# A graph network kernel: node work of two attention passes moved into the passes, and look-ups that share a PSUM bank

## The chip, the cores and the metric

One core of a Trainium2 chip (trn2) runs the whole kernel in one launch. The metric is the time of one execution on the device in microseconds (us); the kernel before is given as the median of three runs. Engines: PE (TensorE), DVE (VectorE), ACT (ScalarE), POOL (GpSimd), SP (SyncE, used here to issue DMAs). Each works through its own instructions in order and waits on semaphores.

## The reference, cut

6250 nodes (49 tiles of 128) with 128 features, 100,000 edges sorted by destination. Four layers, each followed by a residual and a layer norm:

```python
x = _layernorm(x + _L0_gnn_ref(...))   # two graph convolutions (c1, c2), then Wfc
x = _layernorm(x + _L1_gnn_ref(...))   # attention, 8 heads (gat)
x = _layernorm(x + _L2_gnn_ref(...))   # typed attention, 8 heads, 8 types (hgt)
x = _layernorm(x + _L3_gnn_ref(...))   # products of both ends of an edge (l3)

# L1, per node after the edges:   e = leaky(scores_u[src] + scores_v[dst])
probs = ex / s[dst];  out = segment_sum(xh[src] * probs, dst) @ W_ff + b_ff
# L2:   e = (q[dst] * kt[edge_type, src]).sum(-1) * relation_pri * scale
agg = segment_sum(a * vt[edge_type, src], dst)
out = _decomp(agg, node_type, w_comp_a, w_basis_a) + node_feat @ loop_weight + bias
return relu(out)          # _decomp: weights of a node's type, a sum of 4 bases
```

## The kernel before

**Stages.** `new_stage()` begins each; no engine starts one before all have ended the one before. In order: load, degree and sorting of edges (0 to 1279 us of the trace); "b" (first products, table `t0`); passes c1 and c2; a decode stage of index tables; pass gat; stage n3; pass hgt; stage n4; pass l3; final stage n5.

**Passes.** The edges stand in 832 chunks of 128. A half is 8 chunks, a pass has 104 halves, a window is 8 halves (13 windows, `WINDOWS, WH, LAG = 13, 8, 12`). POOL gathers table rows for a half with 8 indirect DMAs (`gathers`, L783) into a ring of 4 buffers (`RING`); SP reloads spilled rows and loads rows of low index parts; ACT writes the landed rows to `spill`.

**`attention_pass`** runs for gat (`head_last`, node features under head-last order) and for hgt. Per half: PE looks up the values of the destination nodes by products with a transposed one-hot (`look_up`, L1861: two groups z of four chunks; in hgt group z goes to bank z, in gat both groups share a bank that alternates between halves by `n_b`). DVE makes the scores (`score`: in gat a reduction and sums, L2094 to L2102; in hgt product L2107 with the gathered rows for z = 0, 1, then reduction L2111 for both). Per window of scores, a scan gives the maximum per destination (`scan_on`, `carry_on`, `scan_back`, `carry_back`, `shift`, with PE's transposes), ACT takes the exponentials (L1794). Twelve halves later (`LAG`) the messages are made (`messages`, L2007), PE adds them per node by products (`weigh`, L819 and L822) and DVE adds those to `acc_att` (`add_up`, L831). After the last gather twelve halves are left; they stand unrolled behind the loop. `windows()` unrolls two windows and loops over the rest.

**Node work.** The sums in `acc_att` are finished in a stage of their own, seven tiles at a time in seven groups. n3, after gat: `attention_out` divides by the sum of exponentials (L2184 to L2187), transposes, product with `W_ff`, residual (L2249, L2250), norm (L863 to L875, root on POOL L885), then transposes of the new x (L903), typed products for k, q, v (L2317, `typed`), and the rows of table `t3`. n4, after hgt: `attention_out`, transposes, products with the four "a" bases (`typed`, `sum_parts` L2472, `base` L2592), loop weight (`loop`), relu and residual (L2485, L2486), norm, transposes, hidden rows `U_T`, rows of `VDE` (L2571, seven additions L2502), `W_T` product, y and z (L2505 to L2512), stores by SP (L2442 to L2444) from one buffer `rows5`.

c2 already has its node work inside the pass: a class `SecondNodes` with steps `vector_step`, `scalar_step`, `tensor_step` for the node tile whose edges are all added, ordered by three counters (raised by PE, lowered by ACT, stepped by DVE), and a tail for the last four tiles.

**Helpers.** `need` waits unless the value is zero or less; `settle` is a no-op; `Chain` makes a DVE instruction wait for the one before it; `underway(t)` tells whether tile t is handled in the loop.

## Time and profile before

| | |
|---|---|
| median of 3 runs | 7802.79 us (7798.22 to 7804.0) |
| the profiled execution's own time | 7791.54 us |
| its span in the profile | 7789.7 us |
| mean granted clock of TensorE | 0.764 of full |
| busy, share of the span | PE 65%, DVE 60%, ACT 42%, POOL 63% |
| gathers L783, 3328 in four passes | 3267.9 us busy, 982 ns each |
| gat pass, n3 | 3577 to 4760, 4760 to 5157 us |
| hgt pass, n4 | 5157 to 6326, 6326 to 6609 us |

How to read it: the shares average over stages with different limits, so each stage is looked at by itself (busy time by stretch), then what its engines waited for (waits: line, releaser, total, times, longest), then single instructions (timeline: start, duration, engine, line, operation, count, and in brackets the idle time before and what ended it). A timeline row with x7 folds seven instructions. SPq and PEq are the queues of those engines. Groups by line give count, busy us, mean ns, then idle time. Granted clock is in shares of 2.4 GHz; 0.5 is 1.2 GHz.

### The profile page before, as it was taken

The numbers are of one execution on the slowest core, as the hardware profiler recorded it, in microseconds if no ns is written. First come the engines' busy times: TensorE is split into PE (matmuls) and PEld (weight loads), VectorE is DVE, ScalarE is ACT, GpSimd is POOL, SyncE is SP. The second block draws the span as 40 slices with busy tenths as digits, with TensorE's granted clock in tenths as the row PEclk, the third lists the DMA queues.
The fourth block names the chain that finished last, engine by engine and source line by source line (L and its number), as shares of the span: only waits on it lengthen the run. The fifth ranks groups of instructions, "written<-read, shape, count | busy, mean of one in ns | idle before, by whom it ended". The sixth has DMA issues, their size and how long they took to land. (4 is left out here: it accounts for less than half of the span.)

```text
span 7789.7 us, 118192 instructions
## 1 busy us (share of the span) xinstructions
PE 5048.5 (65%) x26286; PEld 3799.8 (49%) x26287; DVE 4680.7 (60%) x12672; ACT 3283.6 (42%) x7820; POOL 4932.4 (63%) x4975
## 2 busy tenths in 40 slices
PE   6777775666666777772555557865666565777674
PEld 4556554444454555551444444435555543555453
DVE  7666664555554677874445544435666566566566
ACT  0222221444444455540444434435666641655553
POOL 0677775777776777774777770037777700777774
PEclk5665666888887888885666668977777777999997
DMA  0222221222223222233666672457777822666665
GB/s 27 59 53 55 54 53 48 53 55 55 55 55 47 53 55 54 55 52 87 180 182 178 182 164 85 144 169 220 231 228 228 218 70 81 207 201 200 201 199 140
DMA packets 818177, 921.29 MB, mean 118 GB/s; under 512 B 120930, under 2 KB 657002, under 8 KB 817706
## 3 DMA queue, kind: packets, MB, share of 16 engines
q0 software_dynamic: 198144, 441.54, 23.2%
q1 hardware_dynamic: 403498, 368.52, 16.0%
q10 hardware_dynamic: 216320, 109.07, 4.8%
q14 instruction: 166, 1.36, 0.1%
q8 instruction: 49, 0.80, 0.0%
HBM read 724.85 MB, written 193.87 MB: 118 GB/s over the span
## 5 line engine op out<-in xcount | busy, mean ns | idle before, releaser
L783 POOL DMA_INDIRECT arena<-t,stage_idx x3328 | 3267.9, 982 | 1250.4 <-issue 992.8
L822 PE MATMUL ps<-arena 128*128 128x128 f32 (+2 forms) x8320 | 1805.7, 378 | 780.2 <-DMA arena<-t,stage_idx 643.3
L822 PEld LDWEIGHTS ps<-arena 128*128 128x128 f32 x8320 | 1589.6, 259 | 1046.9 <-issue 946.9
L831 DVE TENSOR_TENSOR arena<-arena,ps 128x512 f32 (+2 forms) x1040 | 834.6, 803 | 741.1 <-PE ps L822 667.7
L739 POOL DMA_INDIRECT d_rec<-arena x784 | 781.6, 997 | 440.1 <-issue 241.4
L2664 POOL DMA_INDIRECT arena<-t,stage_idx x832 | 832.2, 1000 | 296.4 <-issue 226.4
L819 PE MATMUL ps<-int_tmp 128*128 128x512 bf16 (+1 forms) x1664 | 555.6, 402 | 629.4 <-DVE arena L831 353.4
L1861 PE MATMUL ps<-arena 128*128 x2496 | 386.5, 291 | 581.0 <-DVE arena L2087 320.0
L1263 PE MATMUL ps<-arena 128*128 128x416 f16 x3328 | 712.2, 364 | 0.0
L1195 ACT ACTIVATE arena<-arena 128x128 f16<-128x128 f16 x1664 | 662.2, 480 | 6.9
L1861 PEld LDWEIGHTS ps<-arena 128*128 128x128 f32 (+1 forms) x2496 | 340.8, 201 | 638.0 <-issue 616.2
L819 PEld LDWEIGHTS ps<-int_tmp 128*128 128x128 bf16 x1664 | 152.3, 112 | 753.0 <-DVE arena L831 425.8
L1766 ACT ACTIVATE arena<-iota_row,stage_lw 128x128 f32<-128x128 f32 x1664 | 508.7, 388 | 6.8
L1220 DVE TENSOR_SCALAR arena<-iota_row,stage_lw 128x128 f32<-128x128 f32 x1664 | 475.3, 365 | 54.4 <-DVE stage_lw L1212 50.1
L885 POOL TENSOR_TENSOR small<-small,neg_half 128x7 f32<-128x7 f32 x21 | 32.1, 1527 | 715.8 <-DVEq L870 715.8
L700 PE MATMUL ps<-arena 128*128 128x49 f32 x1568 | 323.1, 387 | 248.4 <-DVE arena L591 248.0
L700 PEld LDWEIGHTS ps<-arena 128*128 128x128 f32 x1568 | 316.3, 306 | 286.9 <-issue 229.6
L2697 ACT ACTIVATE arena<-iota_row,small 128x128 f32<-128x128 f32 x832 | 254.5, 388 | 457.3 <-PE ps L822 457.2
L1263 PEld LDWEIGHTS ps<-arena 128*128 128x128 f16 x3328 | 314.8, 108 | 214.2 <-issue 55.3
L2761 DVE TENSOR_TENSOR arena<-ps,arena 128x512 f32<-128x512 f32 x208 | 143.7, 691 | 440.8 <-DMA arena<-t,stage_idx 361.0
L2107 DVE TENSOR_TENSOR arena<-ps,arena 128x512 f32<-128x512 f32 x208 | 135.5, 687 | 310.9 <-DMA arena<-t,stage_idx 268.7
L1231 DVE TENSOR_SCALAR arena<-arena 128x832 f16<-128x832 f16 x832 | 312.7, 436 | 0.0
(445 smaller groups left out, 8257.3 us busy)
## 6 DMA issues: line engine op xcount, KB each, us to landing
spill<-arena ACTq DMA_DIRECT2D x208, 512.0 KB
arena<-spill SPq DMA_DIRECT2D x208, 512.0 KB
arena<-t,stage_idx POOLq DMA_INDIRECT x4160
arena<-d_loT SPq DMA_DIRECT2D x208, 256.0 KB
arena<-s_loT SPq DMA_DIRECT2D x104, 512.0 KB, 4.7
arena<-key_d SPq DMA_DIRECT2D x98, 512.0 KB
t<-arena SPq DMA_DIRECT2D x98, 512.0 KB, 2.9
d_rec<-arena POOLq DMA_INDIRECT x784
```

Source lines behind the costliest of these rows:

```text
L700: last = nc.tensor.matmul(pick_bank(b)[:, i * NT:(i + 1) * NT], at_loT[:, b, i * EC:(i + 1) * EC], run, start=True, stop=True)
L739: pool.indirect_dma_start(out=d_rec[:, :], out_offset=bass.IndirectOffsetOnAxis(ap=row[:, 8 * b + i:8 * b + i + 1], axis=0), in_=recs_st[: ...
L783: pool.indirect_dma_start(out=rows[r][:, i, :], out_offset=None, in_=table, in_offset=bass.IndirectOffsetOnAxis(ap=stage_idx[:, 8 * r + i: ...
L819: nc.tensor.matmul(half[:, :, 0:self.width], zeros16[:, 0:P], self.blank, start=True, stop=False, skip_group_check=True)
L822: return nc.tensor.matmul(self.banks[i // 4][:, bass.ds(self.slot[i], self.width)], weights, rows, start=False, stop=False, skip_group_che ...
L831: nc.vector.tensor_tensor(at, at, got, ALU.add).then_inc(self.added, 1)
L1195: last = nc.scalar.activation(at_r[:, b, a, j], far[:, b, j], ACT.Relu, bias=place_st[:, b, 2 + 2 * a, j:j + 1], scale=place_st[:, b, 3 + ...
L1220: one_hot = nc.vector.tensor_scalar(at[:, s, :], iota_row[:, :], lw_st[:, s, 0:1], lw_st[:, s, 1:2], ALU.is_equal, ALU.mult)
L1263: nc.tensor.matmul(place_bank(a, z), at_r[:, b, a, j], at_q[:, b, j, z * Q_W:(z + 1) * Q_W], start=False, stop=False, skip_group_check=True)
L1766: last = nc.scalar.activation(at[:, b, i], iota_row[:, :], ACT.Abs, bias=minus_lo[:, 8 * b + i:8 * b + i + 1])
L1861: last = nc.tensor.matmul(looked_up(b, z)[:, (i - 4 * z) * tab_w:(i - 4 * z + 1) * tab_w], hot_T[:, b, i * P:(i + 1) * P], source[:, bass. ...
L2664: pool.indirect_dma_start(out=rows[:, i, :], out_offset=None, in_=t4, in_offset=bass.IndirectOffsetOnAxis(ap=stage_idx[:, i:i + 1], axis=0 ...
```

## The change

1. Stage b: a group's seven stores of `t0` are issued by SP (4) and ACT (3).
2. The decode stage is gone. Its steps stand in c2's vector tail and tensor tail, its two stores at the end of c2's SP work.
3. `ThirdNodes` inside gat: from window 3 on, a node tile is finished every two halves: division, added `b_ff`, transpose, product with `W_ff`, residual, norm, written to `x_cur`. The root is ACT's Sqrt with a correction step on DVE. n3 keeps a copy of x, the transposes, the typed products and the rows.
4. `FourthNodes` inside hgt: division, four copies scaled by the node's coefficients (ACT), four transposes, loop weight, bias row and four basis products summed in PSUM, relu and residual, norm. n4 keeps the copy, transposes, hidden rows, `VDE` rows, y, z and the stores.
5. Both groups of look-ups share bank 0. In hgt the second group is looked up after DVE's product of the first, and behind one weighing in PE's order; DVE takes product 0, reduction 0, product 1, reduction 1.
6. `windows()` unrolls four windows.
7. The last group's output stores are issued by SP (4) and ACT (3).

In the diff the numbers of `FourthNodes` are steps of a tile: on DVE 0 is `divided`, 3 `added_up`, 5 `normalized`; on ACT 0 copies x, 1 makes the scaled copies, 2 copies their transposes, 4 is Sqrt; on PE 0 transposes x, 1 the scaled copies, 2 is the six products. `node_step` is the last thing in a half on PE, ACT and DVE. `ThirdNodes` takes one step every two halves.

```diff
 def looked_up(n_b, z):
-    o_ps = n_b * 512 + z * 4 * tab_w if gat else z * 512
+    o_ps = z * 4 * tab_w if gat else 0
...
-    body(0)
-    body(1)
-    with eng.Fori(2, WINDOWS) as w:
+    for w in range(4):
+        body(w)
+    with eng.Fori(4, WINDOWS) as w:
         body(w)
+nodes = Nodes(sums, exp_ps)
+def node_step(of, eng, w, j):
+    of(eng, 4 * w - nodes.FIRST_HALF // 2 + j // 2, j % 2)
+def node_step_behind(of, eng, j):
+    if j >= 3:
+        of(eng, 4 * WINDOWS - nodes.FIRST_HALF // 2 + (j - 3) // 2, (j - 3) % 2)
...
 def look_up(n, b):
-    tiles = tile_numbers(pe, d_tile, 8 * n)
+    look_up.tiles = tile_numbers(pe, d_tile, 8 * n)
     pe.wait_ge(oT_hot, n + 1)
+    looked(n, b, 0)
+    if gat:
+        looked(n, b, 1)
+def looked(n, b, z):
     source = tab_parts if gat else tab
-    for z in range(2):
-        need(pe, scored, 2 * n - 2 if gat else 2 * n + z - 1)
+    need(pe, v_s, 2 * n - 1 if gat else 2 * n + z)
...
         if live(lv):
             weigh(WH * lv + lj, b, 0)
+        if not gat:
+            looked(n, b, 1)
...
+        node_step(nodes.tensor, pe, w, j)
...
     nc.vector.tensor_tensor(tiled(prod[:, z, :]), tiled(looked_up(b, z)), got[:, :, 0:D], ALU.mult).then_inc(v_s, 1)
-for z in range(2):
     dve.wait_ge(v_s, 2 * n + z + 1)
...
+class FourthNodes:
+    FIRST_HALF, TAIL, STEPS = 24, 2 * DONE, 6
...
+    def vector(self, dve, m, b):
+        at = ((5, m - 2), (3, m - 1)) if b else ((0, m),)
+        self.vector_step(dve, 2 * m + b, [(h, t, 1) for h, t in at if underway(t)])
+    def vector_step(self, dve, s, todo):
+        need(dve, self.raised, self.before(s, self.NO_RAISE))
+        need(dve, self.lowered, self.before(s + 1, self.NO_LOWER))
...
+        dve.sem_inc(self.stepped, 1)
+    def added_up(self, dve, t, w):
+        step(nc.vector.scalar_tensor_tensor(r, self.product_bank(w), 0.0, of_tiles(x_cur, t, w), ALU.max, ALU.add))
...
+    def scalar(self, act, m, b):
+        at = ((1, m),) if b else ((4, m - 2), (2, m - 1), (0, m))
...
+            elif h == 1:
+                nc.scalar.activation(x2T, self.features_bank(w), ACT.Copy)
+                for i in range(w):
+                    for q in range(NB):
+                        last = nc.scalar.activation(As[:, (NB * i + q) * D:(NB * i + q + 1) * D], A[:, D * i:D * (i + 1)], ACT.Copy,
+                                                    scale=node_c[:, bass.ds(4 * NB * (t + i) + 3 * NB + q, 1)])
...
+            else:
+                last = nc.scalar.activation(self.bufs[w][10], self.bufs[w][9], ACT.Sqrt)
+    def tensor(self, pe, m, b):
+        at = ((1, m),) if b else ((2, m - 1), (0, m))
+    def tensor_step(self, pe, s, todo):
+        need(pe, self.stepped, self.before(s + 1, self.NO_STEP))
+        need(pe, self.lowered, self.before(s + 1, self.NO_LOWER))
...
-    for i, number in enumerate(numbers(sp, GT * k, GT)):
+    for i, number in enumerate(numbers(sp, GT * k, BY_SP)):
...
-attention_pass("gat", d_src, t2, D + H, 0, v_tab, 3 * H, True)
+attention_pass("gat", d_src, t2, D + H, 0, v_tab, 3 * H, True, ThirdNodes)
...
-attention_pass("hgt", d_typed, t3, 2 * D, D, q_tab, D, False)
+attention_pass("hgt", d_typed, t3, 2 * D, D, q_tab, D, False, FourthNodes)
```

## Rows read from the trace of the kernel before

**Rows 1.** busy by stretch: PE, PEld, DVE, ACT, POOL, PEclk, DMA share
```profile
2600.00:3400.00 800.00, 596.21 (x3414) 441.01 (x3412) 632.64 (x2317) 407.08 (x1244) 609.88 (x625) 0.84 0.22 54
...
3720.00:4640.00 920.00, 493.48 (x2726) 414.60 (x2726) 474.25 (x1132) 380.69 (x1045) 703.39 (x711) 0.65 0.67 180
...
4760.00:5157.00 397.00, 342.97 (x980) 159.96 (x980) 178.66 (x604) 175.95 (x315) 18.57 (x8) 0.97 0.37 130
...
5200.00:6200.00 1000.00, 599.56 (x3556) 537.53 (x3556) 610.46 (x1120) 597.25 (x1246) 763.88 (x776) 0.76 0.77 225
...
6326.00:6609.00 283.00, 183.54 (x665) 104.80 (x665) 189.75 (x402) 61.80 (x98) 10.39 (x7) 0.79 0.17 57
```

**Rows 2.** waits of POOL in hgt (us in total, times, longest)
```profile
POOL arena L783 <- issue: 244.4, 802, 0.3
```

**Rows 3.** waits of POOL in gat
```profile
POOL arena L783 <- issue: 250.5, 822, 0.3
...
POOL arena L783 <- DVE stage_idx L769: 11.6, 4, 10.7
```

**Rows 4.** waits of DVE in ten windows of hgt
```profile
DVE arena L2107 <- DMA arena<-t,stage_idx: 149.0, 47, 5.6
...
DVE arena L2107 <- PE ps L1861: 31.8, 25, 2.1
```

**Rows 5.** waits of DVE in eleven windows of gat
```profile
DVE arena L2094 <- DMA arena<-t,stage_idx: 211.2, 64, 6.9
```

**Rows 6.** timeline of DVE, look-ups late (start, duration, engine, line)
```profile
5863.95 0.69 DVE L2107 TENSOR_TENSOR arena<-ps,arena 128x512 f32<-128x512 f32 x1 [2.06 <-PE ps L1861]
...
5865.66 0.69 DVE L2107 TENSOR_TENSOR arena<-ps,arena 128x512 f32<-128x512 f32 x1 [1.02 <-PE ps L1861]
```

**Rows 7.** timeline of PE in hgt, look-ups and one weighing
```profile
5804.19 3.77 PE L1861 MATMUL ps<-arena 128*128 x16 [3.85 <-ACT arena L1758]
...
5841.31 1.17 PE L822 MATMUL ps<-arena 128*128 128x136 f32 x8
...
5844.40 2.05 PE L1861 MATMUL ps<-arena 128*128 x16 [0.35 <-DVE arena L2111]
```

**Rows 8.** timeline of DVE in c2, a node step
```profile
3392.80 0.16 DVE L1444 RECIPROCAL arena<-arena 128x1 f32<-128x1 f32 x1
...
3393.70 0.35 DVE L1449 TENSOR_SCALAR arena<-x_cur,arena 128x128 f32 x1 [0.16 <-DVE arena L1447]
...
3397.01 0.29 DVE L1438 TENSOR_TENSOR arena<-ps,x_cur 128x128 f32<-128x128 f32 x1 [0.16 <-DVE arena L1434]
...
3397.95 0.15 DVE L1434 TENSOR_SCALAR arena<-arena 128x1 f32<-128x1 f32 x1
```

**Rows 9.** groups of ACT by line, a table load
```profile
L1794 ACT ACT_TABLE_LOAD x1 | 1.3, 1283 | 22.2 <-DMA arena<-t,stage_idx 22.2
```

**Rows 10.** timeline of DVE, the last landing of hgt
```profile
6248.23 1.29 DVE L2107 TENSOR_TENSOR arena<-ps,arena 128x512 f32<-128x512 f32 x2 [8.92 <-DMA arena<-t,stage_idx]
```

**Rows 11.** timeline of DVE, last group of n4, next stage
```profile
6585.10 0.69 DVE L2502 TENSOR_TENSOR arena<-ps,bias_sb 128x512 f32<-128x512 f32 x1 [9.60 <-PE ps L2571]
...
6596.09 1.09 DVE L2507 TENSOR_TENSOR arena<-arena 128x896 f32<-128x896 f32 x1
...
6608.57 0.17 DVE L2742 COPY stage_idx<-s_dst 128x8 int32<-128x8 int32 x1 [7.90 <-PEq L107]
```

**Rows 12.** timeline, first typed product of n3
```profile
4778.53 7.26 PE L2317 MATMUL ps<-arena 128*128 128x512 f32 x12 [1.01 <-ACT arena L2357]
```

**Rows 13.** timeline of DVE, start of the decode stage and of gat
```profile
3562.75 0.21 DVE L1565 TENSOR_SCALAR small<-ps 128x49 f32<-128x49 f32 x1 [5.58 <-PEq L107]
...
3576.86 0.18 DVE L772 COPY stage_idx<-d_src 128x24 int32<-128x24 int32 x1 [4.02 <-PEq L107]
```

**Rows 14.** timeline of SP's queue, stores of t0
```profile
1317.60 15.77 SPq L980 DMA_DIRECT2D t<-arena  x19
```

**Rows 15.** timeline of SP's queue, the last store
```profile
7786.89 0.34 SPq L2833 DMA_DIRECT2D out<-x_cur  x1
```

More of the change, by code:

```diff
@@ L988, in _ @@
                 sp.wait_ge(lo_out, 32)
[L989 removed]
+                sp.wait_ge(t0_out, 16 * NG * BY_SP)
             @block.gpsimd
@@ L996, in _, with table_out_rest @@
             def _(act):
+                def table_out_rest(act, k):
+                    act.wait_ge(xw_rdy, k + 1)
+                    for i, number in enumerate(numbers(act, GT * k + BY_SP, GT - BY_SP)):
+                        act.dma_start(t0[bass.ds(P * number, P), :], acc_gcn[:, bass.ds(GC * k + D * (BY_SP + i), D)]).then_inc(t0_rest, 16)
                 act.wait_ge(order_up, 1)
@@ L1607, in attention_pass @@
+        def attention_pass(which, idx, table, width, keep, tab, tab_w, head_last, Nodes):
             new_stage()
@@ L2396, in rows @@
                         if more and p == 5:
-                            sums_T(k + 1)
-                        if more and p == PIECES - 2:
+                            features(k + 1)
+                        if more and p == 9:
                             features_T(k + 1)
@@ L2513, in turn @@
                     assert step.n == ROWS_V, step.n
-                ahead(dve, first, turn)
+                turns(dve, NG, turn)
             @block.tensor
             def _(pe):
-                def add_row(name, b):
-                    for i in range(GT):
-                        last = nc.tensor.matmul(ps[:, b * 512 + i * D:b * 512 + (i + 1) * D], ones[0:1, :], bias[name][0:1, :], start=False, stop=True, skip_group_check=True)
-                    return last
-                def start(k):
-                    pe.wait_ge(a_rdy, k + 1)
-                    transposes(A, 0).then_inc(t_ps, 1)
-                    pe.wait_ge(t_sb, 2 * k + 1)
-                    pe.wait_ge(xs_in, k + 1)
-                    transposes(xs, 0).then_inc(t_ps, 1)
@@ L2531, in typed @@
-                def typed(k, i):
-                    if i >= 4:
-                        pe.wait_ge(summed, SUMS * (GT * k + i - 3))
-                    nc.tensor.matmul(parts_bank(i), aT[:, i * P:(i + 1) * P], basis["a"], start=True, stop=True).then_inc(parts_ps, 1)
-                def loop(k):
-                    pe.wait_ge(t_sb, 2 * k + 2)
-                    products(x2T, w["L2_gnn_loop_weight"], 2, stop=False)
-                    add_row("L2_gnn_bias", 2).then_inc(lp_ps, 1)
-                def first(k):
-                    start(k)
-                    for i in range(GT):
-                        typed(k, i)
-                    loop(k)
@@ L2547, in turn, with transposed, hidden @@
-                def turn(k, more):
-                    if more:
-                        start(k + 1)
-                        need(pe, v_r, ROWS_V * k)
-                        for i in range(EARLY):
-                            typed(k + 1, i)
-                        pe.wait_ge(t_sb, 2 * k + 4)
+                def transposed(k):
                     pe.wait_ge(x_rdy, k + 1)
                     transposes(x_new, 0).then_inc(xt_ps, 1)
-                    if more:
-                        for i in range(EARLY, 5):
-                            typed(k + 1, i)
+                def hidden(k):
@@ L2559, in turn, with first @@
                     pe.wait_ge(xt_sb, k + 1)
-                    products_T(U_T, x3T, 0).then_inc(h_ps, 1)
-                    if more:
-                        for i in range(5, GT):
-                            typed(k + 1, i)
-                        pe.wait_ge(summed, SUMS * (GT * k + 2 * GT))
-                    else:
-                        pe.wait_ge(v_r, ROWS_V * k)
+                    products_T(U_T, x3T, 2).then_inc(h_ps, 1)
+                def first(k):
+                    transposed(k)
+                    hidden(k)
@@ L2567, in turn @@
+                def turn(k, more):
                     pe.wait_ge(h_sb, k + 1)
@@ L2570, in turn @@
                             pe.wait_ge(v_r, ROWS_V * k + i - 1)
+                        else:
+                            need(pe, v_r, ROWS_V * (k - 1) + GT - 1 + i)
+                        if i == 0:
+                            need(pe, v_r, ROWS_V * (k - 1) + GT + 1)
+                            products(x3T, W_T, 4).then_inc(w_ps, 1)
                         nc.tensor.matmul(rows_bank(i), hT[:, i * P:(i + 1) * P], VDE, start=True, stop=True).then_inc(vde_ps, 1)
-                    products(x3T, W_T, 4).then_inc(w_ps, 1)
-                    if more:
-                        loop(k + 1)
+                        if more and i == 2:
+                            transposed(k + 1)
+                        if more and i == 4:
+                            hidden(k + 1)
                 ahead(pe, first, turn)
@@ L2820, in _ @@
                     one.then_inc(out_rdy, 1)
+                act.wait_ge(out_rdy, NG)
+                act.dma_start(out[(NT - 1) * P:N, :], x_cur[0:LAST, (NT - 1) * D:NT * D]).then_inc(out_rest, 16)
+                for i, number in enumerate(numbers(act, NT - 3, 2, NT - 2)):
+                    act.dma_start(out[bass.ds(P * number, P), :], x_cur[:, D * (NT - 3 + i):D * (NT - 2 + i)]).then_inc(out_rest, 16)
+                act.wait_ge(out_rest, 48)
             @block.sync
```

534 lines of the change are left out of this document (343 added, 191 removed).

## The prediction

> **What bounds the kernel now.** The busy table by stage comes first [rows 1]: columns are busy time of PE, PE's weight loads, DVE, ACT and POOL, then the granted clock. In both attention passes no compute engine is over 61% busy. POOL's own waits say why: in the second attention pass (hgt) its gathers stand back to back with 0.3 us between them [rows 2], and in the first (gat) it is the same but for one stall of 10.7 us [rows 3]. A gather costs 0.98 us and its gap 0.3, so one half (8 gathers) costs 10.26 us and a window (8 halves) 82.1 us: each pass moves at POOL's pace. The stages between the passes (n3, n4) have no gathers at all, so every microsecond taken out of them counts; what is put into a pass is free only up to the slack of the engine that takes it.
>
> That slack is read from DVE's waits: in ten windows of hgt DVE waits 149 us for landings and 31.8 us for PE's look-ups [rows 4]: 14.9 and 3.2 us a window. In gat it waits 211 us in eleven windows, 19.3 a window [rows 5]. These two numbers decide the case.
>
> **What leaves the stages.**
> - n4 loses the division, the typed sums, the loop product, residual, normalization. It takes 282 us now [rows 1]. Left per group: the rows from the first L2502 (6585.1) to the end of L2507 (6597.2), 12.1 us, and then the landing of the stores, because one `rows5` buffer serves all groups: from 6597.2 to the next stage at 6608.6 are 11.4 us [rows 11], about 2.2 of them the change of stage, so 9. A cycle is 21 us. Six cycles, a first group of some 21 (copy, transposes, hidden, rows) and the last 11.4 give 158: **-124**. If the landing is partly hidden by other work it goes to -165; if rows and y, z lie in series it is -115.
> - n3 loses the prologue ahead of the first typed product, 4760.1 to 4778.5 [rows 12], of which the copy, seven transposes and one copy stay, 4.5 us: -14. PE is 86% busy there [rows 1] and loses seven transposes and seven products a group, some 2.4 us by my estimate, times six: -14. **-28**, from -20 to -40.
> - The decode stage (3562.75 to 3576.86, 14.1 us [rows 13]) goes into the vector tail of the pass before, where the next stage must still be begun: its stores' landing stays in part, **-11** (-8 to -14).
> - Stores of t0: 19 of them stand in SP's queue for 15.8 us from 1317.6 [rows 14], 0.83 us each, and the stage ends with them. Shared 4 to 3 with ACT's queue the last products bound it: **-7.5** (-6 to -9). The final stage's last store goes out at 7786.9 [rows 15]; three fewer in that queue: **-2.5** (0 to -3).
> Together -173.
>
> **What enters gat.** Per node tile DVE gets a division, an addition, a residual with statistics and a normalization. The trace shows such steps in the pass before: a normalization from 3392.80 to 3394.05, residual and statistics from 3397.01 to 3398.10 [rows 8]; with division and settling gaps 4.5 us a tile, 18 a window of four tiles. Slack is 19.3: nearly covered. PE and ACT have more room (54% and 41% busy in the same stretch [rows 1]). A stall of POOL needs DVE to be late by more than the ring, three to four halves; I take **+5** (0 to +40). Behind the last landing there is no cover: nine half steps beside weighing that is bound by reloads, +9, and a tail of five steps in series over three engines for the last four tiles, +17 (10 to 25).
>
> **What enters hgt.** Again four tiles a window: division 1.3 us, and residual, statistics and normalization 3.0 us from the same rows, 4.25 a tile, **17 a window** on DVE.
> Beside it the look-ups lose their second bank. Before, PE did both groups in one go: 2.05 us at the fast level of its clock (2.4 GHz), 3.77 at the slow one (1.2 GHz) [rows 7]. Now the second group may start only when DVE has multiplied the first, and in PE's order it stands behind one weighing (1.17 us fast [rows 7], about double slow) and its register loads. Queued behind that wait on PE: the weighing of the other half of sums and the node products; waiting for them: DVE's product of group 1, so DVE's in-order queue. A half on DVE: product and reduction of group 0 take 1.3 us; PE needs weighing plus look-up, 1.2+1.0 us and up to 0.9 for registers fast, 2.2+1.9+0.9 slow. So DVE is held 0.5 to 1.4 us (fast) and 3 to 3.8 (slow) a half, plus about 1 us more for group 0 at the slow clock, since PE's node step now stands ahead of it. The nearest rows are those halves in which the look-up was late already, and DVE waited 2.06 and 1.02 us for the two groups [rows 6]. The granted clock of the pass was 0.76, so half of the time at either level: (8 x 0.9 + 8 x 4)/2 = 19, less 4 in halves 1 and 2 of a window, where the carries give PE time: **15 a window**, between 4 (all fast, carries hide the rest) and 34 (all slow).
> Exp and Sqrt now alternate on ACT. The trace shows three table loads in the whole kernel, 1283 ns each [rows 9]; two a window are added, and ACT (60% busy) hides most: +2.
> Sum: 82.1 - 14.9 - 3.2 = 64 us of DVE that is needed now, + 17 + 15 + 2 = 98 a window against POOL's 82.1: an excess of **16 us**. Nodes are done in ten windows: +160. Taken off: the ring lets DVE fall about 23 us behind without stopping POOL, and at the end of the pass DVE waits 8.92 us for the last landing [rows 10] and about as long for each of the two before it; some 17 of these 26 disappear when it is late anyway. **+120** (0 to +300). After the last landing: left part +10, tail with seven steps for four tiles (sixteen scaled copies, sixteen transposes, 24 products, in series) **+28** (20 to 40).
>
> **The sum.** -173 + 5 + 9 + 17 + 120 + 10 + 28 = +16 on the profiled execution's own 7791.5 us: 7807.5. The median of the runs lies 11.3 us above that execution, so 7819.
>
> **A rule that speaks against the change.** Rows 9 show the loads at 1.28 us, three in all. The Trainium skill (ScalarE: Activation LUTs, "What ACT_TABLE_LOAD costs" and "Table sets: the hidden batching unit") adds about 1.4 us of drain to each, 2.66 in all, and tells to batch calls by set, since exp and sqrt lie in different ones. By that figure the two switches of a window would cost ACT 5.3 us, over 10 windows and two passes 106. No run here shows the drain yet.
>
> **Rivals.**
> A, likeliest (0.36): excess 8 to 20 a window in hgt: pass +40 to +160, total 7739 to 7859, centre 7819.
> B (0.28), POOL's pace holds in hgt. For it: DVE would be 71 to 79% busy at that pace, and the pass before (c2) runs at 79% DVE and 75% PE [rows 1]; when PE has no long waits its clock stays up and each look-up takes 1 us. Against: c2 has no exchange between PE and DVE twice a half. Pass 0 to +40: 7699 to 7739.
> C (0.22), the exchange runs mostly at the slow clock: PE does 60% and idles four us a half waiting for DVE's end of half. Granted clock and busy share go together in [rows 1]: 0.65 at 54%, 0.76 at 60%, 0.84 at 75%. Excess 20 to 35: pass +160 to +310, 7859 to 8009. This is the slower side: one mechanism, the second look-up in PE's order behind product 0; it decides from an excess of about 16 a window, where the 173 are eaten up.
> D (0.06), gat leaves POOL's pace as well: 18 + 2 against 19.3, and PE's node step ahead of the look-up; 4 to 8 a window more, +40 to +80 on A: 7860 to 7900.
> E (0.05), ACT's table loads lie on the path: the exponentials are what DVE's lagging messages wait for, and Sqrt is waited for by DVE's next step. All of two loads of 1.28 us exposed, in 22 windows, is 56 us, of which 20 are in A's sum: 7855. The 2.66 us of the Trainium skill's page would make that 7916.
> F (0.03), n4's landing is hidden and it ends at 118 us: 40 less than A, 7779; that the stage doesn't shrink as told is the other end of this, 7828.
>
> **How the numbers follow.** The point is A's centre, 7819. Range 7715 to 7935: it leaves out the best part of B (0.08) and the top of C (0.1); A's own range is 7739 to 7859. About 0.2% (15.6 us) is what a measurement tells from no change, so faster is below 7787: B, a quarter of A (excess under 13) and F: 0.38. Same, 7787 to 7818: 0.17. Slower: rest of A, C, D, E: 0.45.
>
> **What would show it.** Right: POOL's waits in hgt name something besides issue (the reductions L2111 or the ring), DVE's waits for landings go to nearly nothing, and DVE waits for PE's look-ups 1 to 2 us a half; the pass grows to about 1290 us; n4 about 158, n3 about 369; gat's gathers still 0.3 us apart; ACT_TABLE_LOAD some 40 to 50 times. Wrong: if POOL's gaps in hgt stay at 0.3 it is B and the time is about 7715. If the granted clock in hgt falls under 0.7 it is C. If n4 stays above 200 the stores are not what holds it.

## The result, and the profile after

The changed kernel takes 7955.87 us (median of 8 runs, 7940.46 to 7966.67) against 7802.25 for the kernel before on the same chip: a ratio of 1.0195, interval 1.0184 to 1.0206. It is slower, by 154 us. I had forecast 7819, with 7715 to 7935 as the range. The stages of the two profiled executions, each from the first instruction of a stage to that of the next:

| stage | before | after | difference | my term |
|---|---|---|---|---|
| up to stage b (load, degree, sorting) | 1279.5 | 1283.1 | +3.6 | 0 |
| stage b | 56.6 | 52.7 | -3.9 | -7.5 |
| c1 | 1091.2 | 1088.0 | -3.2 | 0 |
| c2 and the decode steps | 1149.6 | 1138.7 | -10.9 | -11 |
| gat | 1183.2 | 1212.9 | +29.7 | +31 |
| n3 | 396.6 | 368.1 | -28.5 | -28 |
| hgt to its last look-up product | 1092.1 | 1308.8 | +216.7 | +120 |
| hgt behind that | 77.6 | 135.7 | +58.1 | +38 |
| n4 | 282.1 | 178.3 | -103.8 | -124 |
| l3 | 1115.9 | 1120.5 | +4.6 | 0 |
| n5 | 65.3 | 63.3 | -2.0 | -2.5 |

The spans differ by 160.3 us (7789.7 and 7950.0). Three terms carry the miss: hgt's pass 97 us too low, what follows it 20, n4 20. Gat and n3 came out as worked out, and cancel each other. The stages up to stage b are the same code in both kernels, and so is l3; their 3.6 and 4.6 us belong to no part of the change that I can name (the sorting alone takes from 1063 to 1072 us in the traces of this case).

First the page's line of busy time: against PE 65%, DVE 60%, ACT 42% and POOL 63% before, nearly the same shares of a longer span.

```profile
PE 5165.2 (65%) x26727; PEld 3903.9 (49%) x26728; DVE 4794.6 (60%) x13384; ACT 3417.5 (43%) x8262; POOL 4932.8 (62%) x4961
```

The busy table by stretch of the changed kernel (columns as in rows 1): gat, n3, the steady part of hgt, n4. Against [rows 1] hgt is the one in which POOL's share falls, from 76% to 60%, while no other engine is above 63%. Nobody is full there: somebody waits for somebody.

```profile
3720.00:4640.00 920.00, 503.92 (x2793) 419.47 (x2793) 575.16 (x1615) 416.40 (x1136) 705.53 (x704) 0.67 0.67 178
4800.00:5144.00 344.00, 303.70 (x784) 132.51 (x782) 109.04 (x409) 162.11 (x287) 0.00 (x0) 0.99 0.43 150
5500.00:6320.00 820.00, 517.26 (x2869) 455.37 (x2868) 498.73 (x1101) 479.96 (x1100) 494.76 (x493) 0.77 0.61 177
6590.00:6766.00 176.00, 94.62 (x270) 52.88 (x268) 79.75 (x91) 25.16 (x27) 0.00 (x0) 0.76 0.28 91
```

POOL's waits in 820 us of hgt (us in total, times, longest). In [rows 2] there was nothing but the 0.3 us gap; now POOL loses 186 us to `L769`, the copy with which DVE hands over the next indices. The pass has left POOL's pace and moves at DVE's.

```profile
POOL arena L783 <- DVE stage_idx L769: 186.3, 58, 7.1
POOL arena L783 <- issue: 139.1, 435, 1.6
```

The length of a window is read from ACT's exponentials, which come once a window. Timeline of ACT, seven windows apart: 754.44 / 7 = 107.8 us, where POOL's pace is 82.1. Eight windows with node work look like it (105 to 110 us from start to start); the first one takes 100.1, and behind the last the distance is 80.4. (Windows in what follows are the mean of the eight distances from the fourth of these starts to the last but one: 82.9 us before, 107.9 after.)

```profile
5645.83 0.63 ACT L2132 ACTIVATE arena<-arena 128x512 f32<-128x512 f32 x1 [8.96 <-DVE arena L2413]
...
6400.27 0.63 ACT L2132 ACTIVATE arena<-arena 128x512 f32<-128x512 f32 x1 [8.96 <-DVE arena L2413]
```

And DVE's waits in the same 820 us, 7.6 windows. Product L2457 is what L2107 was: it waits 18.0 us a window for look-ups, where [rows 4] showed 3.2. Its waits for landings, 14.9 a window before, are gone. Below it stand rows that I had not priced: the reduction that now waits for its own product (3.2 a window), the turn of the loop (4.3, of which 3.1 were there before), and empty issue time ahead of messages and additions (3.3, under 1 before).

```profile
DVE arena L2457 <- PE ps L2206: 137.0, 80, 8.6
DVE stage_idx L769 <- issue: 32.7, 7, 5.2
DVE arena L2460 <- DVE arena L2457: 24.4, 120, 0.3
...
DVE arena L2357 <- issue: 12.9, 24, 1.6
DVE arena L831 <- issue: 12.5, 32, 1.2
```

### The profile page after: what moved, and what is told of

Its sections match the earlier page's. It is cut to its first block and busy times, and to the rows that moved or that the text cites. A ratio compares the mean times of both kernels' runs of the same rounds, so it can differ in the third digit from the quotient of the medians.

```text
span 7950.0 us, 121230 instructions
## 1 busy us (share of the span) xinstructions
PE 5165.2 (65%) x26727; PEld 3903.9 (49%) x26728; DVE 4794.6 (60%) x13384; ACT 3417.5 (43%) x8262; POOL 4932.8 (62%) x4961
## 3 DMA queue, kind: packets, MB, share of 16 engines
q0 software_dynamic: 198144, 441.54, 22.6%
## 5 line engine op out<-in xcount | busy, mean ns | idle before, releaser
L822 PE MATMUL ps<-arena 128*128 128x128 f32 (+2 forms) x8320 | 1773.2, 373 | 773.9 <-DMA arena<-t,stage_idx 643.3
L822 PEld LDWEIGHTS ps<-arena 128*128 128x128 f32 x8320 | 1559.0, 254 | 1034.1 <-issue 935.4
L2206 PE MATMUL ps<-arena 128*128 x2496 | 441.1, 309 | 344.0 <-DVE arena L2437 186.3
L2206 PEld LDWEIGHTS ps<-arena 128*128 128x128 f32 (+1 forms) x2496 | 380.8, 217 | 409.5 <-issue 387.7
L700 PEld LDWEIGHTS ps<-arena 128*128 128x128 f32 x1568 | 317.0, 307 | 295.9 <-issue 231.6
L2457 DVE TENSOR_TENSOR arena<-ps,arena 128x512 f32<-128x512 f32 x208 | 143.5, 690 | 299.3 <-PE ps L2206 223.2
L2357 DVE TENSOR_TENSOR arena<-arena 128x512 f32<-128x512 f32 x416 | 268.9, 685 | 34.1 <-issue 14.9
```

Of the source, the lines that this page charges most:

```text
L700: last = nc.tensor.matmul(pick_bank(b)[:, i * NT:(i + 1) * NT], at_loT[:, b, i * EC:(i + 1) * EC], run, start=True, stop=True)
L822: return nc.tensor.matmul(self.banks[i // 4][:, bass.ds(self.slot[i], self.width)], weights, rows, start=False, stop=False, skip_group_che ...
L2206: last = nc.tensor.matmul(looked_up(b, z)[:, (i - 4 * z) * tab_w:(i - 4 * z + 1) * tab_w], hot_T[:, b, i * P:(i + 1) * P], source[:, bass. ...
```

## The experiments

Two theories. **X**: the exchange of the look-ups between PE and DVE is what costs. **W**: DVE is full with the node work, whatever the look-ups do. Later came **Q** and **R**: the node steps' places in the queues of PE (Q) and ACT (R) hold the next half's look-up. **W+** is W with a price for the window, 86 to 92 us.

Overview, ratios to the kernel before on the same chip:

| run | ratio | interval | window of hgt, us |
|---|---|---|---|
| the change | 1.0195 | 1.0184 to 1.0206 | 107.9 |
| e2_rest | 1.0005 | 0.9995 to 1.0015 | 83.2 |
| e8_before_shared | 1.0020 | 1.0010 to 1.0030 | 84.9 |
| e1_joint | 1.0132 | 1.0115 to 1.0149 | 102.4 |
| e4_node_late | 1.0171 | 1.0154 to 1.0188 | 105.2 |
| e3_z1_first | 1.0120 | 1.0103 to 1.0136 | 101.0 |
| e5_both_orders | 1.0124 | 1.0107 to 1.0141 | 102.2 |
| e9_joint_late | 1.0048 | 1.0031 to 1.0065 | 95.9 |
| e10_less_dve | 1.0017 | 1.0008 to 1.0027 | 95.0 |
| e13_joint_late_act | 1.0045 | 1.0028 to 1.0062 | 95.5 |
| e15_late_less_dve | 0.9988 | 0.9978 to 0.9997 | 91.1 |
| e7_no_sqrt | 1.0207 | 1.0191 to 1.0222 | 108.6 |
| e6_two_rows | 1.0064 | 1.0047 to 1.0080 | 102.3 |
| e11_best | 1.0055 | 1.0040 to 1.0071 | 100.7 |
| e14_all_orders | 1.0105 | 1.0088 to 1.0122 | 105.7 |
| e12_small_parts | 0.9970 | 0.9959 to 0.9980 | 83.0 |

e1, e9, e10, e13, e15 and e7 leave out a part of the computation, as is said at each: they are bounds, and no kernels to use.

### Which part it is

The whole change without hgt's node work and look-ups (both as before, and n4 as before):

```diff
-attention_pass("hgt", d_typed, t3, 2 * D, D, q_tab, D, False, FourthNodes)
+attention_pass("hgt", d_typed, t3, 2 * D, D, q_tab, D, False, NoNodes)
```

> Everything of the change but the node work and the look-ups of hgt: hgt and n4 are as before. By the stages of the two traces gat grew by 29.7 us and n3 shrank by 28.5, the decode stage gave 10.9, the first passes 3.5, the end lost 2.5: sum -10.6, so 7792 us, a ratio of 0.9986. Theory X and W alike. Rival: some of the slower hgt comes from what the other parts do to it (code of four unrolled windows): then hgt is longer than 1170 us here too and the time is above 7805.

7798.16 us against 7794.75: the same time, 6 us above the 7792 that I expected and below the 7805 of the rival. Hgt's windows are 83.2 us again, with DVE waiting for landings (17.9 us a window) much as in [rows 4]. DVE's waits there in 820 us:

```profile
DVE arena L2471 <- DMA arena<-t,stage_idx: 175.9, 46, 6.5
```

So the four unrolled windows, the decode steps, the shared stores and the node work of gat bring or cost nothing together that can be measured, and all of the loss is in the fourth part with the fifth.

The reverse, the exchange alone on the kernel before:

```diff
 def looked_up(n_b, z):
-    o_ps = n_b * 512 + z * 4 * tab_w if gat else z * 512
+    o_ps = n_b * 512 + z * 4 * tab_w if gat else 0
...
-            need(pe, scored, 2 * n - 2 if gat else 2 * n + z - 1)
...
+        if gat:
+            need(pe, scored, 2 * n - 2)
+        else:
+            need(pe, v_s, 2 * n + z)
...
             weigh(WH * lv + lj, b, 0)
+        if not gat:
+            looked(n, b, 1)
```

> The kernel before with the exchange of hgt alone: both groups share a bank, the second is looked up behind DVE's first product and one weighing. No node work in the pass. DVE has 14.9 us of slack a window. Theory X as I costed it (15 us a window with the clock at both levels) gives 0 to +30 us, 7802 to 7832, with DVE's waits for landings nearly gone; if the exchange costs nothing by itself (W), the same time as before and waits for landings of 10 us a window or more.

7811.69 against 7794.75, a ratio of 1.0020. DVE's waits in 820 us, 9.7 windows:

```profile
DVE arena L2116 <- PE ps L1868: 170.5, 86, 5.4
DVE arena L2119 <- DVE arena L2116: 30.5, 149, 0.3
...
DVE arena L2116 <- DMA arena<-t,stage_idx: 8.5, 3, 3.7
```

The 3.2 us a window of waits for look-ups have become 17.7, the reductions that wait for their own product add 3.2, and the 14.9 of waits for landings have shrunk to 0.9. The exchange alone costs DVE nearly 18 us a window, and 14 of them are paid from the slack. X's size was about right (15 forecast for these waits, 17.7 measured, and 3.2 on top); by itself it is nearly free. It becomes dear when the node work stands in the same slack. That the node work alone is not free either is what the next run shows.

### The exchange and PE's order, with the node work in place

The exchange taken out of the changed kernel, all instructions kept (the first group's values are overwritten, so this is a bound):

```diff
     looked(n, b, 0)
-    if gat:
-        looked(n, b, 1)
+    looked(n, b, 1)
...
-    need(pe, v_s, 2 * n - 1 if gat else 2 * n + z)
+    need(pe, v_s, 2 * n - 1 if gat else 2 * n)
```

> The changed kernel with one thing different: in hgt PE does both groups of look-ups of a half in one go, into the same bank, so the second overwrites the first and DVE multiplies both groups with the second group's values (that part of the computation is left out). All instructions stay, but for the exchange between PE and DVE within a half. In the changed kernel ten windows of hgt lost 18.6 us each on DVE waiting for look-ups, 3.2 before. Theory X (the exchange is the cost): 10 to 15 of the 25 us of excess a window go, hgt's gathers end 100 to 150 us earlier: 7805 to 7855 us. Theory W (DVE is simply full with the node work, the exchange fills time that it would lose anyway): less than 30 us gained, over 7925.

7897.62 us, 1.0132: a gain of about 50 us, 5.5 a window, between the two theories. Node work without the exchange still costs 1.3% against the kernel before. DVE still waits 11.4 us a window for look-ups (row below, 820 us, eight windows), and PE's own waits say for what PE was waiting: for the end of DVE's half (`L1831`, the count of `stepped`), 27 us a window, in the two node steps that stand ahead of the look-up.

```profile
DVE arena L2454 <- PE ps L2205: 91.4, 40, 4.0
```

```profile
PE ps L1924 <- DVEq L1831: 134.6, 32, 7.2
PE ps L1927 <- DVEq L1831: 80.6, 24, 6.5
```

PE's node step behind the next half's first look-up, with the exchange left as it is:

```diff
     look_up(n, b)
+    if not gat:
+        if j or not isinstance(w, int) or w:
+            nodes.tensor(pe, 4 * w - nodes.FIRST_HALF // 2 + (j - 1) // 2, (j - 1) % 2)
...
-        node_step(nodes.tensor, pe, w, j)
+        if gat:
+            node_step(nodes.tensor, pe, w, j)
```

> The changed kernel, but PE's node step of a half stands behind the first look-up of the next half instead of at the end of its own. Theory Q (the node step holds the first look-up back, since it waits for DVE's end of half): the 5 us a window that DVE waits for the first group go, -50 us, 7905, and what DVE waits for the second group stays. Theory X, the second look-up alone is what costs: within 20 us of 7956.

7930.65, 1.0171: 2.7 us a window, half of what Q expected, and 25 us in all by the medians, 19 by the ratios: at the edge of its rival's 20. DVE's waits for look-ups are hardly less, 135.2 us of the same 820 us instead of 137.0. The second look-up ahead of the weighing instead:

```diff
+    if not gat:
+        looked(n, b, 1)
     lv, lj = lagging(w, j)
     if live(lv):
         weigh(WH * lv + lj, b, 0)
-    if not gat:
-        looked(n, b, 1)
```

> The changed kernel with the second look-up of hgt ahead of the weighing in PE's order, still behind DVE's first product. The exchange stays, only its length changes: weighing and its register loads (2.1 us fast, 3.1 slow) no longer stand in it, but PE idles for the product. DVE's waits for look-ups, 17 us in each of the last windows of the changed kernel, should fall by 6 to 10 if the length is what counts: 7860 to 7900 us. If it is the mere wait for each other that costs: 7940 or more.

7886.64, 1.0120: 6.9 us a window, 59 us in all. The length of the exchange counts: DVE's waits for look-ups are halved, to 8.6 a window. The granted clock of that stretch is 0.83, not 0.77, so the order and the clock changed together, and the gain isn't divided between them.

```profile
DVE arena L2457 <- PE ps L2206: 69.7, 79, 2.3
```

> Both orders of PE changed: the second look-up ahead of the weighing, and PE's node step behind the next half's first look-up (alone it gave 25 us). If the two add: 7840 to 7875 us. If each only hides what the other exposes, no better than the better of the two alone.

7892.63, 1.0124: they don't add. Each hides what the other exposes.

PE's node step late and the exchange away, as a bound in which the first group's values are overwritten:

> A bound: both groups looked up in one go into one bank (the first group's values are overwritten, that part of the computation is left out) and PE's node step behind the look-ups of the next half. DVE should then wait for PE by less than 3 us a window. What is left of the excess is DVE's own work. In e1_joint a window took 102.4 us with 11.4 of waits for look-ups and 3.4 for the rows of the scan. Theory W+ (DVE is full by itself: 64 + 17 for the nodes + 3.2 for the separate products): a window of 86 to 92 us, 7810 to 7840 us in all. Theory Q (all excess beyond POOL's pace was waiting for PE): 82 to 84 us a window, below 7775.

7835.14, 1.0048, a window of 95.9. The waits for look-ups are 2.5 us a window, less than before the change. A window is still 13 us longer than before, and above the 86 to 92 of W+, though the time is within W+'s 7810 to 7840. Now PE waits for ACT, 15 us a window (row of PE): the one-hot `L2096` stands behind ACT's node step.

```profile
DVE arena L2460 <- PE ps L2205: 21.2, 9, 2.6
```

```profile
PE ps L2205 <- ACT arena L2096: 130.7, 31, 6.9
```

### What is left without PE's part

Is it DVE's own work? Of the single tiles in hgt, DVE's division and normalization are left out:

```diff
     for h, t, w in todo:
+        if w == 1 and h != 3:
+            continue
```

> As e9_joint_late (which took 95.7 us a window, 7835 in all), and DVE's division and normalization of the 45 single tiles in hgt are left out with their waits (the outputs of hgt's nodes are then wrong). That is 1.35 and 1.05 us a tile, 9.6 a window. If DVE's own instructions are what is left of the excess, a window takes 86 to 88 us and the time is 7750 to 7770. If it is the round of waits among PE, ACT and DVE in a node step, which stays, a window stays above 92 and the time above 7805.

The median is 7804.78, at the edge of the band for W's rival, and a window is 95.0, 0.9 less, for 9.6 us of DVE work that was taken out. In time the kernel gained more than these windows show, some 24 us (1.0048 to 1.0017): by the traces hgt is 20 us shorter, 8 of them in these eight windows, 5 in the other distances and 7 behind the last. Even so it is about a fifth of the work that went (45 tiles of 2.4 us). Most of what was freed turned into waiting; DVE now waits for look-ups, for the weighing and for ACT's scaled copies (820 us, 8.6 windows):

```profile
DVE arena L2462 <- PE ps L2207: 57.8, 32, 3.4
DVE arena L831 <- PE ps L822: 39.0, 32, 2.0
...
DVE w_sb L1852 <- ACT bias_sb L1897: 33.3, 22, 4.1
```

So it looked like a round among the queues, and R named its member: ACT.

```diff
     if not gat:
         transposed_hot(n, k, b)
+        if j != 3:
+            behind()
...
-        node_step(nodes.scalar, act, w, j)
+        if gat:
+            node_step(nodes.scalar, act, w, j)
```

> As e9_joint_late (both groups looked up in one go, the first group's values left out; PE's node step behind the next look-ups), and ACT's node step also stands behind its next one-hot. Theory R (what is left is the round: ACT's one-hot waits behind ACT's step, that for PE's step, PE's look-up for the one-hot): a window of 84 to 89 us instead of 95.7, 7740 to 7785 in all. Theory W+ (DVE's own work): 93 or more, 7820 to 7840.

7824.31, 1.0045, a window of 95.5: R fell too. DVE's waits for the look-ups are unchanged (21.2 us in e9, 22.6 here), and the one for the ACT step that is now late grew from 19.2 to 44.3:

```profile
DVE arena L1863 <- ACT bias_sb L1895: 44.3, 10, 5.9
...
DVE arena L2470 <- PE ps L2215: 22.6, 9, 2.6
```

> As e13_joint_late_act, with DVE's division and normalization of the single tiles in hgt left out (9.6 us of DVE a window; outputs of hgt's nodes wrong). In e10 this gave 1 us a window, since DVE only waited longer. If the round is gone now and DVE is the bound, it gives 4 or more a window against e13, down to POOL's 82 to 84, and some 7700 to 7740 in all. If another round has taken over, again no more than 2.

7776.58, 0.9988, a window of 91.1: 4.4 less than e13 for the same 9.6 us of DVE work that was worth 0.9 in e10. It isn't POOL's 82 to 84 that I had expected if DVE were the bound. With ACT's step late, DVE's work counts for half, and the other half turns into waiting for ACT (10.7 us a window, 5.2 in e13):

```profile
DVE w_sb L1852 <- ACT bias_sb L1897: 96.6, 21, 6.7
```

Then with nothing left out of the computation:

> The whole computation: e11_best (second look-up ahead of the weighing, two row buffers in n4, stage b's stores between the copies; 7829 us, 100.4 a window) with PE's and ACT's node steps behind the next half's look-up and one-hot. PE's alone gave nothing beside the changed order of look-ups (e5 against e3). Theory R: the round is cut, 5 to 9 us a window less, 7750 to 7780 us, faster than before. If the exchange of the look-ups itself is the longer chain: within 15 us of 7829.

7867.00, 1.0105: it is worse than e11_best by 38 us, and some 90 above what R had forecast. PE now stands in front of the second look-up, waiting for DVE's product, 28 us a window, and DVE waits for look-ups 13.4 us a window, 8.5 in e11_best. That DVE's half is then held by work that PE has queued behind this look-up is my reading; no run takes it apart:

```profile
PE ps L2217 <- DVE arena L2474: 218.2, 54, 10.3
```

What these runs show together: a half of hgt has five hand-overs (look-up to product, product to look-up, DVE's step to PE's, PE's to ACT's, ACT's to DVE's), and each of the orders tried within the three queues leaves some of them end to end. None of the waits that were taken out alone is the cause. That it is a round is argued from these runs; no run takes all the hand-overs away and keeps the work. In e13, DVE's 95.5 us a window hold 7.8 of waits for PE and ACT (the two rows, in 8.6 windows); the other 88 are its instructions, the gaps within them and the turn of the loop. That is 5.6 over POOL's pace by DVE alone, exchange or not, and most of the rest of the 25 is waiting for each other.

### Table loads

```diff
-last = nc.scalar.activation(self.bufs[w][10], self.bufs[w][9], ACT.Sqrt)
+last = nc.scalar.activation(self.bufs[w][10], self.bufs[w][9], ACT.Copy)
```

> The changed kernel with a Copy in place of the Sqrt in the node steps of gat and hgt (the root of the variance is left out, so the norms are scaled wrongly). All instructions stay, but no ACT table has to be loaded between Exp and the root: 44 of the 46 loads of 1.28 us go. My sum had 2 us a window for them: 7936 (-20). Rival, by 1.28 us each and all of it on the path: -56, 7900; by the 2.66 us that the Trainium skill (ScalarE: Activation LUTs, What ACT_TABLE_LOAD costs) gives for a switch, all on the path: -117, 7839. Fully hidden: 7956.

The groups of ACT in the changed kernel that are table loads: 22 for Exp and 11 in each pass for Sqrt, 1283 ns each.

```profile
L2132 ACT ACT_TABLE_LOAD x22 | 28.2, 1283 | 91.0 <-DMA arena<-t,stage_idx 90.8
...
L1901 ACT ACT_TABLE_LOAD x11 | 14.1, 1283 | 2.1 <-PE ps L1924 1.9
```

With Copy, which leaves out the root, three are left in the kernel, and the time is 7954.51, a ratio of 1.0207 with an interval that covers the change's: 43 loads fewer, and nothing that can be measured. The load ahead of the exponentials falls into time in which ACT waits for DVE's `shift` anyway: it ends at 5636.87 in the row of 5645.83 above, which waits 8.96 us more. My 2 us a window were too many. Nor does the trace show a drain, of which the prediction said that no run showed it yet: the load ahead of a root begins and ends within 0.02 us of its neighbours.

```profile
5661.48 0.24 ACT L2112 ACTIVATE arena<-arena 128x64 f32 x1
5661.73 1.28 ACT L1901 ACT_TABLE_LOAD   x1
5663.03 0.20 ACT L1901 ACTIVATE arena<-arena 128x1 f32<-128x1 f32 x1
```

The Trainium skill's duration of a load (ScalarE: Activation LUTs, "What ACT_TABLE_LOAD costs") agrees with these rows. Its rule against such a mixture (the same page, "Table sets: the hidden batching unit") has a consequence that doesn't reach the end of this kernel.

### n4

> As e5_both_orders, and in n4 two buffers for the rows that are stored, taken in turn, with the seven groups unrolled. In the changed kernel a cycle of n4 takes 24.2 us, of which about 9 are the landing of the stores. Theory L (the landing holds the cycle): 12 to 16 us a cycle, n4 60 to 70 us shorter than in e5_both_orders. Rival: products and DVE's rows hold it, less than 20 us.

```diff
-rows5 = scratch(TYPED_AT, GT * R5).rearrange("p (t f) -> p t f", f=R5)
+rows_two = [scratch(TYPED_AT + i * GT * R5, GT * R5).rearrange("p (t f) -> p t f", f=R5) for i in range(2)]
...
-    need(dve, dma_n, STORES * k)
+    rows5, dma_n = rows_two[k % 2], dma_two[k % 2]
+    need(dve, dma_n, STORES * (k // 2))
```

7845.33 against 7892.63 for the same kernel with one buffer, and n4 takes 126.5 instead of 178.3: 52 us, where theory L expected 60 to 70 and its rival less than 20. Timeline of DVE in the changed kernel, one cycle: the rows begin at 6622.64 and 6647.18, 24.5 apart, and the wait before each is for the last store (6.34 and 6.81 us idle, 9.8 and 10.4 from the end of L2765).

```profile
6622.64 1.50 DVE L2760 TENSOR_TENSOR arena<-ps,bias_sb 128x512 f32<-128x512 f32 x2 [6.34 <-DMA dp_dram<-arena]
...
6635.67 1.09 DVE L2765 TENSOR_TENSOR arena<-arena 128x896 f32<-128x896 f32 x1
...
6647.18 1.50 DVE L2760 TENSOR_TENSOR arena<-ps,bias_sb 128x512 f32<-128x512 f32 x2 [6.81 <-DMA dp_dram<-arena]
```

With two buffers the same instructions are 15.3 us apart (6604.48 to 6619.77), and nothing waits for a store:

```profile
6603.36 1.09 DVE L2786 TENSOR_TENSOR arena<-arena 128x896 f32<-128x896 f32 x1
6604.48 1.42 DVE L2776 TENSOR_TENSOR arena<-ps,bias_sb 128x512 f32<-128x512 f32 x2
...
6619.77 0.69 DVE L2776 TENSOR_TENSOR arena<-ps,bias_sb 128x512 f32<-128x512 f32 x1
```

So the landing held the cycle, as the prediction had it.

### Put together

> The changed kernel with what helped: the second look-up ahead of the weighing, two row buffers in n4, and in stage b ACT's stores of a group issued between its copies instead of behind all four. e3_z1_first took 7887; the two buffers gave 47 in e6_two_rows against e5_both_orders; stage b should end 5 us earlier. 7835 us, a ratio of 1.005. If hgt's excess is as large as I think (about 17 a window even so), it stays slower than before.

7828.83, 1.0055: as expected, the best whole version with the node work of hgt inside, and slower than before.

> The kernel before with only the small parts of the change: decode merged into c2's tail, stores of stage b and of the end on two queues (ACT's between its copies), four windows unrolled. Both attentions' node work stays in n3 and n4. Decode gave 10.9 us in the traces, stage b should give 5 to 7, the end 0 to 2: 7780 us, a ratio of 0.998. If the merged decode gives its gain back in gat, 7790 or more.

7766.02 against 7791.90, a ratio of 0.9970 (0.9959 to 0.9980): the small parts alone are faster than both kernels, by 26 us, 14 below the 7780 that I expected. By the profiled executions (23.4 us apart) stage b is 2.2 us shorter, c2 with the decode steps 8.5, gat 4.1 and n5 2.6. Another 3.2 lie ahead of stage b, in code that is the same in both; these and the rest aren't assigned.

Stage b is to be read from its own start, since the same code ahead of it ends at different times. Rows from the timelines of SP, ACT and DVE in the changed kernel: the stage's first instruction, the last stores in both queues, and the first instruction of DVE in c1:

```profile
1283.10 0.40 SPq L972 DMA_DIRECT2D arena<-d_rec  x1
...
1314.78 13.46 SPq L981 DMA_DIRECT2D t<-arena  x16
...
1321.47 11.73 ACTq L1001 DMA_DIRECT2D t<-arena  x12
...
1335.82 0.18 DVE L772 COPY stage_idx<-d_src 128x24 int32<-128x24 int32 x1 [11.55 <-PEq L107]
```

The stage takes 52.7 us, where it took 56.6 before: 3.9 of the 7.5 that I forecast. SP's queue, which ended last 53.9 us into the stage before, is done at 45.1; the last of ACT's twelve stores is issued at 50.1, and it is this queue that ends last. I took ACT's order for the fault (nine stores ahead of one of its copies, twelve behind the last), and in e11, e12 and e14 they stand between the copies instead. The same rows of e12, with one of ACT's copies:

```profile
1276.29 0.40 SPq L972 DMA_DIRECT2D arena<-d_rec  x1
...
1304.03 7.47 ACTq L1001 DMA_DIRECT2D t<-arena  x9
...
1307.91 20.07 SPq L981 DMA_DIRECT2D t<-arena  x16
...
1311.74 0.92 ACT L1007 ACTIVATE arena<-ps 128x896 f32<-128x896 f32 x1 [8.21 <-issue]
...
1330.65 0.18 DVE L772 COPY stage_idx<-d_src 128x24 int32<-128x24 int32 x1 [6.28 <-PEq L107]
```

That order is the worse one: 54.3 us here, and 54.2 to 54.7 in the three, against 52.1 to 54.0 in the twelve traces with the order of the change (ten of them below 53). The copy at 1311.74 waits 8.2 us behind nine stores; DVE's last product ends 48.1 us into the stage, where it ended after 40.5 before and 41.2 in the changed kernel, and the stores on SP, which wait for these products, end 51.7 us into it. The earlier start of c1 in e12 is not the work of this order.

## Why the prediction was wrong

The forecast's 7819 had the sign, and the place of the loss was among its cases: its slower rival C, hgt's exchange at more than 20 us of excess a window, with 7859 to 8009, had 0.22. It was not the likeliest, and the range ended below the result.

**What bounds the kernel**: right. In e2_rest and e12 hgt is at POOL's pace, and the time follows what is taken from the stages between.

**The stages**: n3 -28 (-28.5) and decode -11 (-10.9) hold. n4 came to -104 instead of -124, outside of the -115 to -165 that I allowed: a cycle is 24.5 us, not 21. The landing was sized well (9, measured 9.8 to 10.4), the rows were not: 14.1 from the first addition to the end of L2765, against 12.1 in [rows 11]. Within these rows DVE waits 5.6 us for PE; that PE finds its banks free only as DVE frees them, since DVE's first addition waits for the store, is my reading. Stage b gave 3.9 of 7.5: I let the last products bound it, and what ended last is the queue that took the work. The final stage held, 65.3 to 63.3 us, -2.0 for -2.5. There three stores of 0.5 us stand in ACT's queue, behind its last computation.

**gat**: the sum is right (+29.7 for +31), and in part by luck. Up to its last scores the pass is 10.6 us longer (+5 forecast, up to 40 allowed), and what stands behind them 19.0 (+26). Its gathers stand 0.3 us apart but for 10.3 us in all, and DVE has 155.6 us of waits for landings left in eleven windows, 14 a window, against 19.3 in [rows 5]. The added 18 us came mostly out of other waits: for the weighing DVE waited 62.7 us in these windows before, and 15.3 now.

```profile
DVE arena L2444 <- DMA arena<-t,stage_idx: 155.6, 50, 6.3
```

**hgt, the pass** (+120, measured +217): the step that failed is the sum of 98 us a window, where 107.9 were measured. Term by term: look-up waits 15 forecast, 18.0 measured. DVE's node steps, 17 forecast, are 1.35 us a tile for the division and 2.35 for the rest, 14.8 a window, a little less. Table loads 2 forecast, 0 by e7. What was missing are the small gaps: reductions that wait for their own product 3.2, the turn of the loop 1.2 and issue gaps 2.5 more than before, and 1.3 more for the rows of the scan, which PE also does later. Together 105 of the 107.9; the last 3 I can't assign. The structural fault was larger than these: I added DVE's costs up as if the exchange and the node step were independent, while PE's, ACT's and DVE's node steps wait for each other and for the exchange in a round. The runs show that taking out single members of the sum gives much less than their price: with the exchange gone 11.4 of the 18.0 us of look-up waits stayed (e1), and 9.6 us of DVE work gave 0.9 a window (e10). A sum of the bound engine's terms was too low here, and I had taken it for the centre. I had named the price of the slow clock as C's cause; the granted clock was 0.77, as before (0.76), so C's mechanism was right in its place, PE's order, and wrong in the clock.

The 40 us that I took off for ring and last landings were at most 33 by the numbers (10 windows of 25 are 250, the pass grew by 217).

**hgt behind the pass** (+38, measured +58): the tail is in series as said, and it runs at the slow level of PE's clock, which no term of mine had. The busy table of this stretch gives a granted clock of 0.50 (1.2 GHz), behind 7.8 us in which PE waited:

```profile
6560.00:6587.00 27.00, 16.63 (x64) 14.17 (x64) 6.33 (x30) 2.35 (x6) 0.00 (x0) 0.50 0.00 1
```

Timeline of the changed kernel: sixteen transposes 3.7 us, four copies, then the 24 products (twelve instructions a tile in the profile) from 6567.94 to 6580.9, 13 us. One tile's twelve took 2.0 us in the pass at a moment of the fast level (6445.04 to 6447.03), so some 5 of these 13 are the clock by my estimate; the other 15 of the miss aren't assigned.

```profile
6561.85 3.68 PE L1924 MATMUL ps<-ident,arena 128*128 128x128 f32 x16 [7.84 <-DVEq L1831]
...
6565.76 2.04 ACT L1899 ACTIVATE arena<-ps 128x512 f32<-128x512 f32 x4
...
6578.82 2.08 PE L1930 MATMUL ps<-arena 128*128 128x128 f32 x8
6581.04 0.16 DVE L1863 RECIPROCAL arena<-arena 128x1 f32<-128x1 f32 x1 [19.30 <-PE ps L1930]
...
6587.94 0.95 ACT L2810 ACTIVATE arena<-x_cur 128x896 f32<-128x896 f32 x1 [3.11 <-PEq L107]
```

**The rivals**: B (POOL's pace holds) is excluded by POOL's waits above. D didn't happen: gat kept POOL's pace. E, the table loads on the path, is excluded by e7. F is the reverse of what n4 did. And the chance of "faster" should have been 0.40 by the parts that it names (0.28, a quarter of 0.36, 0.03), not 0.38.

## What to carry to other kernels

Slack beside the engine that paces a loop can be spent once: the exchange alone was nearly free here (1.0020), the node work without the exchange cost 1.3% (e1, a bound), and the two in the same 15 us cost 2%. Before two features are put into one slack, the hand-overs that they add to the loop are to be counted as well as the microseconds: where three in-order queues wait for each other several times in an iteration, removing one wait shows the next. And work that leaves a stage is worth what the stage's next limit leaves: n4 gave 104 us, and 156 with a second buffer, and a queue relieved of 21 stores gave 3.9 us of 8.8, since the other queue then ended last. A stage is to be timed from its own start: by the time at which c1 begins, the worse of the two orders of ACT's stores looks like the better one.

## What the runs showed of the hardware

- Stores issued by ACT cost its own instructions their place: in e12 a copy waits 8.2 us behind nine of them. Twelve took 11.7 us of issue in the changed kernel, 0.98 us each; runs of the same stores took 0.80 to 0.91 each on SP, and 0.83 to 0.86 on ACT in e12.
- Taking away 43 table loads of 1.28 us on ACT could not be measured at the end (e7: 1.0207, 1.0191 to 1.0222, the change 1.0184 to 1.0206), because they fell into waits.
- The granted clock changed with the order of PE's short tasks: 0.77 in hgt with 107.9 us a window, 0.83 with 101.0 in e3, when the second look-up stands ahead of the weighing and PE's busy time is nearly the same (517 and 511 us of 820).
- In the tail behind hgt, where PE is busy 16.6 of 27 us with waits between its steps, the granted clock was 0.50 (6560 to 6587).
- An ACT_TABLE_LOAD of 1.28 us stands between two ACTIVATEs of ACT with 0.02 us on either side (5661.73 in the changed kernel).
